# A six-layer decoder on one core: early transposes, later waits, parallel clears, and a tensor sent through DRAM

### What is the reference?

```python
x = _layernorm(x + _L0_attn_ref(x, ...))    # phase attention: sine and cosine of x/(1+|w|)+b as q and k, causal softmax
x = _layernorm(x + _L0_xattn_ref(x, ctx_1024, ctx_1024, ...))   # cross attention: x is q, ctx is k and v, no q/k projections
x = _layernorm(x + _L0_ffn_ref(x, ...))     # fake-quantized FFN
x = _layernorm(x + _L1_attn_ref(x, ...))    # self attention
x = _layernorm(x + _L1_xattn_ref(x, ctx_1024, ...))             # shared: cross attention with one k/v head for all 16 q heads
x = _layernorm(x + _L1_ffn_ref(x, ...))     # ternary FFN

# _L0_ffn_ref; act_qdq takes its scale from the largest magnitude of the whole tensor
x = act_qdq(x)
up = act_qdq(x @ lpbq_dequant(w_up).T)
gate = act_qdq(x @ lpbq_dequant(w_gate).T)
sig = fixed_qdq_u16(jax.nn.sigmoid(gate))
gate = act_qdq(gate * sig)
o = act_qdq(gate * up)
return o @ lpbq_dequant(w_down).T
```

### Which lines change?

Four things are changed. Phase attention turns the first four batches of x and ctx for cross attention and saves them to DRAM before its block ends. Waits for weights and constants move from the start of an engine's program to their first use, and memsets move partly to VectorE and are split by slot. Semaphores of phase and cross attention are cleared by GpSimd inside the FFN, those of self, shared and ternary at the very end; clears are shared out to five engines. In the FFN the up products are made once, copied by ScalarE to a stage, written to DRAM and read back; shared steps begin after self step 10 where it was 12.

```diff
 def clear(nc, sems):
     with nc.Block() as block:
         @block.gpsimd
         def _(pool):
-            for s in sems:
+            for s in sems[0::5]:
                 pool.sem_clear(s)
+        @block.sync
+        def _(sp):
+            for s in sems[1::5]:
+                sp.sem_clear(s)
...
+TURNED_BEFORE = {"cross": 4, "self": 0, "shared": 0}
+def has_piece(kind, name, u):
+    return in_range(u) and not (name in ("xT", "cT") and u < TURNED_BEFORE[kind])
...
     # attention, sync
         def read_rows(u):
-            sp.wait_ge(rows_saved, 16 * (u + 1))
+            wait(sp, rows_saved, 16 * (u + 1 - E))
...
-        if not shared:
-            sp.wait_ge(set_up, 2)
+        if cross:
+            read_rows(0)
+        load_weights()
...
     def tensor(pe):
-        pe.wait_ge(weights_in, 16 * LOADS)
-        pe.wait_ge(set_up, 3)
...
             if name in ("q", "k"):
                 pe.wait_ge(moved["xT"] if own else x_in, u + 1 if own else 16 * (u + 1))
+                if u == 0:
+                    pe.wait_ge(weights_in, 16 * LOADS)
...
     def gpsimd(pool):
         if shared:
-            pool.memset(w_k4[:, :, :], 0.0).then_inc(set_up, 1)
+            pool.memset(w_k4[:, :, :], 0.0).then_inc(rows_set, 1)
         else:
-            pool.memset(k_rows[:, :, :, :], 1.0).then_inc(set_up, 1)
-        pool.memset(neg_max[:, :, :, :], 0.0)
-        pool.memset(v_ones[:, :, :, :, DH:32], 0.0).then_inc(set_up, 1)
...
+            for slot in range(4):
+                pool.memset(k_rows[:, slot, :, :], 1.0).then_inc(rows_set, 1)
...
     def vector(dve):
+        nc.vector.memset(neg_max[:, :, :, :], 0.0).then_inc(v_set, 1)
+        nc.vector.memset(v_ones[:, :, :, :, DH:32], 0.0).then_inc(v_set, 1)
...
 # phase_attention, sync
+                if n == B - 1:
+                    sp.wait_ge(phases_ready, B)
+                    for u in range(EARLY):
+                        sp.dma_start(c_stage[:, u, :, :], ctx_dram[u].rearrange("(t p) d -> p t d", p=P)).then_inc(c_in, 16)
+            for u in range(EARLY):
+                sp.wait_ge(next_moved, 2 * u + 2)
+                sp.dma_start(turned_dram[u].rearrange("(t p) s -> p t s", p=P), xc_t[:, u, :, :]).then_inc(next_saved, 16)
+            sp.wait_ge(next_saved, 16 * EARLY)
...
 # phase_attention, tensor (ScalarE has move_next in the same place)
+                if n == B:
+                    for job in range(2 * EARLY):
+                        turn_next(job)
...
 # fake_quant_ffn, tensor
-            for i in range(N):
-                products(2, up_t, i, up2_ready)
-                if i == 1:
-                    turn_peak(K_UP)
-                if i == 3:
-                    spread_scales(K_UP)
-                if i == 5:
-                    turn_peak(K_SILU)
-                if i == 7:
-                    spread_scales(K_SILU)
+            for k in (K_UP, K_SILU):
+                turn_peak(k)
+                spread_scales(k)
...
+        @block.sync
+        def _(sp):
+            for q in range(PAIRS):
+                sp.wait_ge(up_kept, q + 1)
+                sp.dma_start(up_dram[q], up_stage[q % 2]).then_inc(up_saved[q % 2], 16)
+            sp.wait_ge(up_ready, PAIRS)
+            for q in range(PAIRS):
+                sp.wait_ge(up_saved[q % 2], 16 * (q // 2 + 1))
+                wait(sp, up_rounded, q - BACK + 1)
+                sp.dma_start(up_back[:, q % BACK, :, :], up_dram[q]).then_inc(up_in[q % BACK], 16)
...
+            def keep_up(q):
+                act.wait_ge(up_ready, q + 1)
+                wait(act, up_saved[q % 2], 16 * (q // 2))
+                wait(act, up_peaked, q - 1)
+                nc.scalar.activation(up_stage[q % 2], pair_of(PAIRS + q), ACT.Copy).then_inc(up_kept, 1)
...
             def round_up(q):
-                act.wait_ge(up2_ready, q + 1)
+                act.wait_ge(up_in[q % BACK], 16 * (q // BACK + 1))
                 wait(act, prod_done, q - 2)
-                nc.scalar.activation(up_int[:, q % RING, :, :], pair_of(2 * PAIRS + q), ACT.Copy, scale=per_scale_of(K_UP)).then_inc(up_rounded, 1)
+                nc.scalar.activation(up_int[:, q % RING, :, :], up_back[:, q % BACK, :, :], ACT.Copy, scale=per_scale_of(K_UP)).then_inc(up_rounded, 1)
...
             round_gate(0)
+            keep_up(0)
             for q in range(PAIRS):
                 take_sigmoid(q)
                 if q + 1 < PAIRS:
                     round_gate(q + 1)
+                    keep_up(q + 1)
                 round_sigmoid(q)
...
             pool.memset(ones[:, :], 1.0).then_inc(set_up, 1)
+            for s in passed_sems:
+                pool.sem_clear(s)
...
             def see_up(q):
-                dve.wait_ge(up_ready, q + 1)
-                see(K_UP, q, pair_of(PAIRS + q), up_peaked)
+                dve.wait_ge(up_kept, q + 1)
+                see(K_UP, q, up_stage[q % 2], up_peaked)
...
 # decoder_kernel
-        at = own.index(("self", 12)) + 1
+        at = own.index(("self", 10)) + 1
```

More of the change, by code:

```diff
@@ L49, in _ @@
         def _(pool):
-            for s in sems:
+            for s in sems[0::5]:
                 pool.sem_clear(s)
+        @block.sync
+        def _(sp):
+            for s in sems[1::5]:
+                sp.sem_clear(s)
+        @block.scalar
+        def _(act):
+            for s in sems[2::5]:
+                act.sem_clear(s)
+        @block.vector
+        def _(dve):
+            for s in sems[3::5]:
+                dve.sem_clear(s)
+        @block.tensor
+        def _(pe):
+            for s in sems[4::5]:
+                pe.sem_clear(s)
 def over_batches(eng, step, first, last, lead, lag):
@@ L155, in attentions @@
         for kind, (ctx_dram, weights) in inputs.items():
-            last = attention(nc, kind, stack, sems, ring, stages, banks, tiles, x_all, consts, ctx_dram, weights, turned_dram, x_peaks, last)
+            last = attention(nc, kind, stack, held, sems, ring, stages, banks, tiles, x_all, consts, ctx_dram, weights, turned_dram, x_peaks, last)
             stages[kind] = last
-        stack.callback(clear, nc, sems)
         block = stack.enter_context(nc.Block())
@@ L189, in _, with attention @@
                 next(programs[kind], None)
-def attention(nc, kind, stack, sems, ring, stages, banks, tiles, x_all, consts, ctx_dram, weights, turned_dram, x_peaks, earlier):
+def attention(nc, kind, stack, held, sems, ring, stages, banks, tiles, x_all, consts, ctx_dram, weights, turned_dram, x_peaks, earlier):
     ident = consts["ident"]
@@ L261, in attention @@
     LOADS = len(weights) + (2 * DT - 1 if own else 0) + (8 if shared else 0)
-    weights_in, set_up, ones_ready = sem("weights_in"), sem("set_up"), sem("ones_ready")
-    c_in = sem("c_in")
+    weights_in, set_up, ones_ready, rows_set, v_set = (sem(name) for name in ("weights_in", "set_up", "ones_ready", "rows_set", "v_set"))
+    c_in = [sem(f"c_in{i}") for i in range(0 if own else CS)]
     turned, blocks_saved = sem("turned"), sem("blocks_saved")
-    x_in, rows_saved, rows_in = sem("x_in"), sem("rows_saved"), sem("rows_in")
+    x_in, rows_saved, rows_in = sem("x_in"), sem("rows_saved"), [sem(f"rows_in{i}") for i in range(4)]
     max_turned = sem("max_turned")
@@ L291, in tile_cols, with load_weights @@
         return t.rearrange("p (t s) -> p t s", t=NT) if not shared else t.rearrange("p (s t) -> p t s", t=NT)
-    stage = Stage(exp_done, max_taken, made, moved, normed)
+    stage = Stage(kind, exp_done, max_taken, made, moved, normed)
     def sync(sp):
[L296 to L309, removed]
+        def load_weights():
+            for name, t in w_sb.items():
+                sp.dma_start(t[:, :, :], weights[name].rearrange("(t p) n -> p t n", p=P)).then_inc(weights_in, 16)
+            if own:
+                for c in range(2 * DT):
+                    sp.dma_start(b_qk[:, c:c + 1], weights["b_qk"].rearrange("(c p a) -> c p a", p=P, a=1)[c]).then_inc(weights_in, 16)
+                sp.dma_start(b_v[:, :], weights["b_v"].rearrange("(a n) -> a n", a=1).broadcast_to([P, D])).then_inc(weights_in, 16)
+            if cross:
+                sp.dma_start(b_out[:, :], weights["b_out"].rearrange("(a n) -> a n", a=1).broadcast_to([P, D])).then_inc(weights_in, 16)
+            if shared:
+                sp.wait_ge(rows_set, 1)
+                for j in range(4):
+                    for dt in range(DT):
+                        sp.dma_start(w_k4[:, dt, 32 * j:32 * j + DH],
+                                     weights["w_kv"].rearrange("(t p) n -> t p n", p=P)[dt, :, 0:DH]).then_inc(weights_in, 16)
@@ L346, in read_rows @@
         def read_rows(u):
-            sp.wait_ge(rows_saved, 16 * (u + 1))
+            wait(sp, rows_saved, 16 * (u + 1 - E))
             wait(sp, exp_done, H * (u - 3))
-            wait(sp, rows_in, 64 * u)
+            wait(sp, rows_in[u % 4], 64 * (u // 4))
+            if not shared and u < 4:
+                sp.wait_ge(rows_set, u + 1)
             for j in range(4):
```

(64 more changed lines are left out.)

91 lines of the change are left out of this document (48 added, 43 removed).

### What does the profiler show before the change?

The page is one execution under the profiler, slowest core; times in us unless marked ns, Lnnn a source line. Parts: engine busy times, 40 slices in busy tenths (PEclk is TensorE's granted clock), DMA queues, the critical chain, the costliest instruction groups (busy, mean ns, idle before and its releaser), DMA issues. The chain is left out here.

```text
span 1878.8 us, 38579 instructions
## 1 busy us (share of the span) xinstructions
PE 1612.5 (86%) x15030; PEld 1078.8 (57%) x15030; DVE 1174.0 (62%) x2113; ACT 1047.7 (56%) x1602; POOL 517.3 (28%) x592
## 2 busy tenths in 40 slices
PE   5999955999996699999795999999799999953775
PEld 4777644666663344444684666666566777632554
DVE  7866633667772345976562767678365667614995
ACT  4888820566654236956321556656435656625996
POOL 1254551033345100000121002111200222245896
PEclk9999985799997799999897999999878999976888
DMA  3223325556542000000003444444535555221001
GB/s 118 93 88 108 96 91 119 107 133 156 142 107 82 1 0 1 1 0 1 0 1 65 76 89 92 82 89 64 110 77 120 138 140 144 80 65 43 24 29 40
DMA packets 235779, 141.43 MB, mean 75 GB/s; under 512 B 114000, under 2 KB 234192, under 8 KB 235600
## 3 DMA queue, kind: packets, MB, share of 16 engines
q1 hardware_dynamic: 235600, 138.96, 30.7%
HBM read 77.57 MB, written 61.34 MB: 74 GB/s over the span
## 5 line engine op out<-in xcount | busy, mean ns | idle before, releaser
L566 ACT ACTIVATE self_probs<-self_bank 128x512 f32<-128x512 f32 x512 | 268.4, 600 | 99.9 <-PE self_bank L474 98.5
L700 DVE TENSOR_REDUCE self_neg_max<-self_bank 128x2 f32<-128x512 f32 x256 | 158.7, 682 | 109.9 <-PE self_bank L482 109.8
L700 DVE TENSOR_REDUCE shared_neg_max<-self_bank 128x2 f32<-128x512 f32 x256 | 159.9, 680 | 100.5 <-PE self_bank L482 100.5
L700 DVE TENSOR_REDUCE cross_neg_max<-cross_bank 128x2 f32<-128x512 f32 x256 | 160.3, 681 | 84.6 <-PE cross_bank L482 84.0
L1390 PE MATMUL ffn_banks<-ffn_x_turned,up_turned 128*128 128x512 f32 x384 | 166.2, 593 | 0.0
L566 ACT ACTIVATE cross_probs<-cross_bank 128x512 f32<-128x512 f32 x256 | 134.0, 599 | 56.8 <-PE cross_bank L474 56.8
L482 PE MATMUL cross_bank<-cross_rows 16*128 16x256 f32 x1024 | 146.9, 454 | 6.7 <-DMA cross_rows<-turned 6.7
L474 PE MATMUL cross_bank<-cross_rows 17*128 17x256 f32 x1024 | 137.8, 418 | 12.8 <-DVE cross_z L736 5.4
L482 PE MATMUL self_bank<-shared_k_rows,shared_rows 16*128 16x256 f32 x1024 | 137.6, 427 | 7.5 <-DMA shared_rows<-shared_rows_turned 6.9
L482 PE MATMUL self_bank<-self_rows 16*128 16x256 f32 x1024 | 132.4, 402 | 4.8 <-DMA self_rows<-self_rows_turned 4.7
L474 PE MATMUL self_bank<-self_rows 17*128 17x256 f32 x1024 | 130.6, 395 | 6.2 <-DMA shared_w_k<-in_L_xattn_w_kv_dram 2.5
(11 more groups left out here) (237 smaller groups left out, 3586.9 us busy)
## 6 DMA issues: line engine op xcount, KB each, us to landing
phase_heads<-phase_heads_t SPq DMA_DIRECT2D x16, 512.0 KB, 2.9
turned<-cross_xc_t SPq DMA_DIRECT2D x16, 512.0 KB, 5.6
cross_rows<-turned SPq DMA_DIRECT2D x64, 128.0 KB, 4.3
cross_heads<-cross_heads_t SPq DMA_DIRECT2D x16, 512.0 KB, 4.7
self_rows_turned<-self_qk_t SPq DMA_DIRECT2D x16, 512.0 KB, 2.9
self_rows<-self_rows_turned SPq DMA_DIRECT2D x64, 128.0 KB, 4.4
shared_heads<-self_heads_t SPq DMA_DIRECT2D x16, 512.0 KB, 2.9
x_all<-in__x_dram SPq DMA_DIRECT2D x16, 256.0 KB, 3.9
```

What stands on the lines that cost most here:

```text
L566: nc.scalar.activation(probs[:, half, h % 8, :], bank("scores", n * H + h)[:, :], ACT.Exp, scale=exp_scale).then_inc(exp_done, 1)
L700: nc.vector.tensor_reduce(neg_max[:, u % 2, plain_head(i), :], bank("plain", u * H + i)[:, :].rearrange("p (t s) -> p t s", t=NT), AXX, AL ...
```

### How fast was the old version?

| what | value |
|---|---|
| time, median of 3 runs | 1885.62 us (1883.07 to 1887.36) |
| the profiled execution: time, span | 1880.57 us, 1878.8 us |
| TensorE matmuls, busy | 1612.5 us (86%) |
| VectorE, ScalarE, GpSimd, busy | 1174.0, 1047.7, 517.3 us |
| end of cross attention, first FFN instruction of GpSimd | 621.1, 624.6 us |
| FFN: ScalarE's gate rounding, sigmoid, sigmoid rounding, 24 each | 27.4, 27.2, 25.0 us |
| FFN: those three run from, to | 728.5, 807.5 us |
| `turned` (512 KB), issue to landing, median of 16 | 5.6 us |

### Did it help?

New time over old: 0.9718, so faster.

The changed kernel takes 1831.28 us in the median of 4 runs (1829.04 to 1836.65), the kernel before 1885.18 us, also in the median of 4. The ratio is 0.9718, with a 95% interval of 0.9694 to 0.9743: about 54 us less. The profiled execution took 1830.36 us with a span of 1828.6 us, 50.2 us less than the span before. VectorE's busy time barely moved (1179.5 us), ScalarE's grew to 1068.7 us, and TensorE's fell to 1535.1 us.

What follows compares the result with a forecast made beforehand. Bound by TensorE in steady attention, by ScalarE, VectorE and TensorE in turn in the FFN, by chains of small waits at seams. Sum: -16 + 2 - 3 - 4.5 - 6 - 8 - 10, about -46 us: 1840 us, range 1812 to 1864.

Steps and rivals of the forecast that it cites:

- The clears of semaphores: Between blocks: GpSimd's clears removed or split, weights awaited later, about -3, -4.5 and -6 us; 4.15 us of clears before cross attention.
- third seam: Between FFN and self attention: clears removed or split and weights awaited later, about -4.5 us.
- The first seam: Phase to cross attention: four batches turned early let rows be read at once, first score product some 8 us in; about -16 us.
- The longer drain of phase attention: End of phase attention: two us may come back, +2 us in the sum.
- The FFN: FFN: 24 up-tile copies on ScalarE about +18 us; second up pass gone, product phase bound by VectorE, about -26 us; net -8.
- The strongest way to a slower kernel: FFN: 24 up tiles return from DRAM one by one, 5.6 us each, 134 us against about 55; time near 1918 us.
- The order of self and shared: Passage from self to shared attention: shared steps two places sooner fill part of TensorE's thin stretch, about -10 us.

### Why was the prediction right, and where a term was off?

The forecast of 1840 us (1812 to 1864) held the measured 1831.28 us, and the direction was right. It was a sum of about -46 us where about -54 was measured in the medians. The stretches that the sum named changed by -48.2 us between the two traces, and no term was off by more than 2.3 us; the stretches that it did not name changed by -1.9 us together.

**The main cause is waiting that was taken off the path, most of it at the four seams, the times between the last work of one block and the first work of the next: they were 30.5 us shorter of 50.2 us in all.** The FFN gave 10.3 us and the order of self and shared steps 8.7 us. Putting single parts back shows what each is worth. With serial clears by one engine alone, the kernel took 1848.5 us, 17.3 us more, and its trace shows 17.0 us at the seams and the end: the largest part. With the old order of self and shared steps alone it took 1842.85 us, and that stretch 11.2 us more. Without the early turning alone it took 1842.35 us, and its first seam was 9.0 us longer. With the up products made twice again the FFN took 10.2 us more, though the median only 4.2 us. With the old waits alone the seams were 4.3 us longer. These five stretches make about 52 us. That the parts simply add is not shown: the old waits also lengthened the start of self attention by 9.7 us, more than the whole change had won there.

- **The clears of semaphores** were forecast at 4.15 us at the first seam (inside its term), then 3, part of 4.5, and 6 us. They measured 4.1, 3.2, 2.5 and 6.6 us: the first and third from the kernel with serial clears, the others from the traces before and after. The step was right. The whole third seam, behind the FFN, gave 3.5 us where 4.5 were forecast. Left out of the sum was the price at the end: semaphores kept until then cost 1.1 us more after the last output row.
- **The first seam** was forecast at -16 us and measured -17.2 us, from 25.15 to 7.94 us. But the early turning alone makes 9.0 of it; the clear makes 4.1, the later waits for memsets and weights 2.5, and about 1.6 us are not put down to anything.
- **The longer drain of phase attention** (the last steps of its pipeline, into which the early transposes go) was forecast at +2 us. The step is not borne out: the traces show +1.3 us from the first to the last norm, but six kernels with the early turning had 201.6 to 203.1 us there, the changed kernel without it 204.4 and the kernel before 201.6. No cost can be told from the variation between runs.
- **The FFN** was forecast as +18 us for copying 24 up tiles out and -26 us for the second pass of products and the scale chains that queued behind them. Measured were +17.1 us, then -8.2 us on the scales and -20.1 us on the product phase, -28.3 together. The mechanism was right: in the product phase, from 840 to 860 us, VectorE was busy for 20.0 of 20 us, as forecast, and ScalarE for 19.3. The size was off, a net of -10.3 us instead of -8.
- **The strongest way to a slower kernel** was that up tiles come back one after another at 5.6 us each. With one slot instead of eight that is nearly what happened: 4.9 us a tile, a product phase of 116.6 us instead of 59.9, and 1895.9 us. Eight slots avoided it: the trace puts none of ScalarE's waits down to a read.
- **The order of self and shared** was forecast at -10 us and measured -8.7 us between the traces, 11.2 us with only the order put back. It filled the thin stretch in part, as forecast: 388 matmuls in 50 us instead of 328. What went is two waits of TensorE for shared attention's x and rows to come back from DRAM, 2.3 and 6.9 us in the kernel before, 1.9 and 7.2 us with the old order put back, and none in the changed kernel.
- **Not in the forecast at all** were the body of cross attention, 312.0 to 307.1 us, and the start of self attention, 2.0 us shorter. The body took 307.0 to 313.9 us in six kernels with the same waits, so the 4.9 us may be the run's own, and its cause stays open. With the old waits and counters put back it took 316.6 us, 4.9 us of it a wait for the second batch's rows that the kernel before did not have. At the start of self attention the kernel before let TensorE wait 2.5 us for weights that only shared attention uses; the changed kernel has no such wait, and with the old waits put back it was 4.1 us.

The last gap, from 50.2 us between the two traces to 54 us between the medians, is the choice of execution: the profiled one of the kernel before took 1880.57 us, 4.6 us under its median, that of the changed kernel 0.9 us under.

### What carries over to other kernels?

Look at the seams between stages before the busiest stage: at each, list what the first useful instruction waits for, and move only that to its first use. Recomputing a tensor because its scale comes late can be replaced by a trip through DRAM, but the gain is what remains after the copies on the engine that bounds the phase, and it needs several reads in flight: here eight slots won 10 us, and one slot made the whole kernel no faster than before. A wait for one transfer holds up every later transfer of the same queue: with one counter for all loads of ctx TensorE waited 4.9 us for the second batch's rows, with a counter for each slot 0.2 us. When parts are undone one by one on runs that vary by several microseconds, compare the stretches between events, not only the totals.

### What did the runs show of the hardware?

- Clearing semaphores has a visible price: with the clears by one engine put back, each of the four seams was 2.5 to 7.6 us longer.
- A long idle time of TensorE cost no more than a short one. In the changed kernel it idles 57 us before the last FFN scale, in the kernel before 8 us. The windows after that idle time, of the changed kernel (stretch, length, busy us and count of PE, PEld, DVE, ACT, POOL; PEclk, the granted TensorE clock as a share of full speed, DMA, GB/s):

```profile
866.00:872.00 6.00, 0.95 (x3) 0.58 (x3) 4.71 (x13) 0.14 (x1) 0.00 (x0) 0.50 0.00 0
872.00:876.00 4.00, 2.94 (x7) 2.43 (x8) 3.32 (x5) 4.00 (x5) 0.00 (x0) 0.50 0.00 0
...
880.00:884.00 4.00, 4.00 (x20) 3.53 (x19) 0.00 (x0) 0.00 (x0) 0.00 (x0) 1.00 0.00 0
```

and of the kernel before:

```profile
898.00:904.00 6.00, 0.95 (x3) 0.57 (x3) 4.71 (x13) 0.00 (x0) 0.00 (x0) 0.50 0.00 0
904.00:908.00 4.00, 2.74 (x7) 2.23 (x8) 3.52 (x6) 3.94 (x5) 0.00 (x0) 0.50 0.00 0
...
912.00:916.00 4.00, 4.00 (x20) 3.54 (x19) 0.00 (x0) 0.00 (x0) 0.00 (x0) 1.00 0.00 0
```

Both stand at 0.50, that is 1.2 GHz, when the down products start, and both stand at 1.00, 2.4 GHz, 7 us later; from the first widened tile to GpSimd's part of the last norm it is 90.3 us and 89.7 us. The Trainium skill, TensorE: Matmul & The Clock Gate, section "What's actually happening", names these two levels as the idle and the busy state, and the windows agree: 57 us of idle time led to the same level as 8 us. With one slot for the tiles that come back TensorE idled 117 us at this place; it was at 0.50 too, and the same stretch took 90.7 us.

- Reads of 512 KB from DRAM into eight slots moved 279 GB/s (window from 810 to 840 us), landing in 4.6 us in the median; one at a time they landed in 3.5 us.
